# First attention: scores on row tiles of 32 partitions, fewer masked copies of the keys, units ordered by head

**Profile.** One profiled execution on the slowest core, in us unless ns is written; L12 is line 12 of the kernel. 1 busy time (PEld: TensorE's weight loads), 2 busy tenths in 40 slices (PEclk: granted clock), 3 DMA queues, 4 the chain that ended last, 5 costly groups with the idle time before them and its releaser, 6 DMA issues.

```text
span 1039.3 us, 15675 instructions
## 1 busy us (share of the span) xinstructions
PE 968.4 (93%) x4480; PEld 618.4 (60%) x4480; DVE 676.8 (65%) x2301; ACT 493.1 (47%) x1578; POOL 197.7 (19%) x319
## 2 busy tenths in 40 slices
PE   6889888888779999999999999999999999999996
PEld 4444444445534867777777768875555555675553
DVE  3999999998875445454544454225777777636675
ACT  2777877774643034444444443014555656613221
POOL 1443334441120281000000000112222222010000
PEclk9999999998969999999999999999999999999998
DMA  9400000000020000010101000011000000000000
GB/s 322 166 10 0 10 0 10 0 1 1 22 81 1 1 16 31 16 30 15 30 15 30 15 15 1 1 51 51 1 1 0 0 0 0 1 1 1 5 11 26
DMA packets 8917, 25.69 MB, mean 25 GB/s; under 512 B 1872, under 2 KB 4304, under 8 KB 8016
## 3 DMA queue, kind: packets, MB, share of 16 engines
q1 hardware_dynamic: 8880, 25.24, 7.1%
HBM read 24.18 MB, written 1.05 MB: 24 GB/s over the span
## 4 chain that ended last, share of the span: by engine, by line
PE 75%; DVE 16%; issue 6%; ACT 1%; DMA 1%; POOL 1%; DVEq 1%; SPq 0%; POOLq 0%; ACTq 0%
PE bank L838 11%; PE bank L1274 7%; PE bank L1067 6%; PE bank L844 5%; PE bank L884 5%; PE bank L1051 5%; PE bank L457 4%; PE bank L1039 3%; PE bank L1059 3%; DVE nmax L561 3%; PE bank L1074 3%; PE bank L786 3%; PE bank L876 3%; PE bank L862 3%; PE bank L776 2%
## 5 line engine op out<-in xcount | busy, mean ns | idle before, releaser
L838 PE MATMUL bank<-xT,wD 128*128 128x512 f32 x256 | 120.1, 593 | 1.1 <-ACT att L927 1.1
L286 POOL TENSOR_SCALAR vareps<-mv 128x1 f32<-128x1 f32 x48 | 13.3, 277 | 549.8 <-DVE mv L268 461.7
L987 DVE COPY big<-bank 128x256 f32 (+1 forms) x64 | 27.2, 425 | 103.6 <-PE bank L877 103.4
L934 ACT ACTIVATE E<-E,nmax 128x128 f32<-128x128 f32 (+1 forms) x128 | 57.1, 447 | 77.5 <-DVE nmax L970 77.5
L561 DVE TENSOR_REDUCE nmax<-bank 128x2 f32<-128x512 f32 x128 | 87.4, 683 | 5.9 <-PE bank L457 5.8
L516 ACT ACTIVATE csg<-bank,nmax 128x256 f32<-128x256 f32 x128 | 59.5, 469 | 36.8 <-DVE nmax L561 36.8
L1274 PE MATMUL bank<-big,xT 128*128 128x512 f32 x160 | 72.6, 596 | 0.0
L295 ACT COPY xT<-bank 128x256 f32<-128x256 f32 x32 | 11.9, 372 | 123.6 <-PE bank L241 123.6
L1140 ACT COPY PT<-bank 128x512 f32<-128x512 f32 x64 | 37.5, 585 | 68.9 <-PE bank L1059 68.9
L1067 PE MATMUL bank<-PT,kvtok 128*64 128x256 f32 x256 | 68.9, 392 | 0.7 <-ACT PT L1140 0.7
L457 PE MATMUL bank<-rope_t,PT 128*128 128x512 f32 x128 | 67.8, 611 | 1.2 <-issue 1.2
(11 more groups left out here) (221 smaller groups left out, 2224.2 us busy)
## 6 DMA issues: line engine op xcount, KB each, us to landing
wD<-in_wD SPq DMA_DIRECT2D x16, 384.0 KB, 3.0
big<-in_wF SPq DMA_DIRECT2D x1, 2560.0 KB, 8.8
big<-in_woE SPq DMA_DIRECT2D x1, 2048.0 KB, 18.0
woD<-in_woD SPq DMA_DIRECT2D x1, 2048.0 KB, 7.4
xT<-in_xT SPq DMA_DIRECT2D x1, 1024.0 KB, 4.9
wqk<-in_wqk SPq DMA_DIRECT2D x4, 256.0 KB, 2.6
woD<-in_ctxtok SPq DMA_DIRECT2D x2, 512.0 KB, 7.4
big<-in_ctxT SPq DMA_DIRECT2D x1, 1024.0 KB, 7.9
```

The source lines that it names most:

```text
L838: ins = pe.matmul(bk[:, :], wD[par][:, c % 2, k, :], xT[:, k, (c // 2) * 512:(c // 2) * 512 + 512], start=(k == 0), stop=(k == KD - 1))
L934: ins = act.activation(E2[b % 2][:, c], E2[b % 2][:, c], ACT.Exp, scale=-1.0, bias=nmax[:, b, s:s + 1], accum_out=sums[:, b, s:s + 1])
```

**Starting point.**

| what | value |
|---|---|
| time, median of 3 runs | 1038.44 us |
| span of the profiled execution | 1039.3 us |
| DVE busy, 60 to 240 us | 180.0 of 180 us |
| PE busy, 60 to 240 us | 160.4 us |
| ACT busy, 60 to 240 us | 141.9 us |
| score matmuls L457 | x256 records, 593 to 611 ns each |
| key masking L605 on POOL | 79.8 us, x128 |
| ordinary unit on DVE, start of one scaling (L575) to the next, from 134.94 to 136.39 us | 1.45 us |
| unit with a projection on PE, start of one score (138.15 us) to the next (140.09 us) | 1.94 us |
| score start (138.15 us) to the start of the projection (139.01 us) that follows it | 0.86 us |
| turn (transposes) after the output matmuls, its start (144.24 us) to the next score's (144.52 us) | 0.28 us |

**Computes.**

```python
def _L0_attn_ref(x, q1_w, k1_w, q2_w, k2_w, v_w, o_w, lambda_param):
    q1 = _heads(x @ q1_w.T, B, S)
    k1 = _heads(x @ k1_w.T, B, S)
    q2 = _heads(x @ q2_w.T, B, S)
    k2 = _heads(x @ k2_w.T, B, S)
    v = _heads(x @ v_w.T, B, S)
    scale = jnp.sqrt(jnp.float32(HEAD_DIM))
    attn1 = jax.nn.softmax(jnp.einsum('bhqd,bhkd->bhqk', q1, k1) / scale, axis=-1)
    attn2 = jax.nn.softmax(jnp.einsum('bhqd,bhkd->bhqk', q2, k2) / scale, axis=-1)
    lam = lambda_param.reshape(1, NUM_HEADS, 1, 1)
    out = jnp.einsum('bhqk,bhkd->bhqd', attn1 - lam * attn2, v)
    out = out.transpose(0, 2, 1, 3).reshape(B, S, D_MODEL)
    return out @ o_w.T
```

**Patch.** The key operand is masked once for each of the two scores, for all four heads together: 2 GpSimd operations per round instead of 8. A score matmul reads only the 32 partitions of its head, as a row tile, in both operands. The masked keys shrink from 2048 to 512 columns. Units run over the 4 heads first, then over the query halves. The wait of GpSimd for the earlier output matmuls moves from the last head's mask to the copy of the values.

```diff
--- before.py
+++ after.py
@@ -73,7 +73,7 @@
         identb = sb("identb", [P, P], BF16)
         causal = sb("causal", [P, 2 * P])
         kidx = sb("kidx", [P, SEQ])
-        rowsel = sb("rowsel", [P, 2 * GRP])
+        rowsel = sb("rowsel", [P, 2])
         cos_t = sb("cos_t", [P, SEQ])
         sin_t = sb("sin_t", [P, SEQ])
         neghalf = sb("neghalf", [P, NT])
@@ -112,7 +112,7 @@
         E4 = [E2[0][:, :], E2[1][:, :], csg[:, 0:512], csg[:, 512:1024]]
         PT = [sb(f"PT{i}", [P, 512]) for i in range(2)]
         PT0 = [att[:, i * 2048:(i + 1) * 2048].rearrange("p (j w n) -> p j w n", j=GRP, w=2) for i in (0, 1)]
-        Kz = [a.rearrange("p (j w n) -> p j w n", j=GRP, w=2) for a in (att[:, 4096:6144], rope_t[:, :])]
+        Kz = [a.rearrange("p (w n) -> p w n", w=2) for a in (att[:, 4096:4608], att[:, 4608:5120])]
         QK = PT
         Vg = [sb(f"Vg{i}", [P, 2, GRP * HD0]) for i in range(2)]
         spare = sb("spare", [P, 4])
@@ -450,12 +450,13 @@
 
             def score(r, par, u, free):
 
-                j, s = u // 2, u % 2
-                pe.wait_ge(S["a_kz"], 4 * r + j + 1)
+                j, s = u % GRP, u // GRP
+                rows = slice(32 * j, 32 * j + 32)
+                pe.wait_ge(S["a_kz"], r + 1)
                 if free is not None:
                     pe.wait_ge(S["a_ex"], free)
-                pe.matmul(bank[u % 4][:, :], QK[par][:, s * P:(s + 1) * P],
-                          Kz[par][:, j, :, :].rearrange("p w n -> p (w n)"), start=True, stop=True).then_inc(S["a_s"], 1)
+                pe.matmul(bank[u % 4][:, :], QK[par][rows, s * P:(s + 1) * P],
+                          Kz[par][rows, :, :].rearrange("p w n -> p (w n)"), start=True, stop=True).then_inc(S["a_s"], 1)
 
             pe.wait_ge(S["ld_x"], 16)
             project(0, 0, 0, 0)
@@ -534,7 +535,7 @@
             def probs(n, par, u):
 
                 act.wait_ge(S["a_tr"], n + 1)
-                act.copy(PT0[par][:, u // 2, :, (u % 2) * P:(u % 2) * P + P],
+                act.copy(PT0[par][:, u % GRP, :, (u // GRP) * P:(u // GRP) * P + P],
                          bank[4 + u % 2][:, 0:SEQ].rearrange("p (k n) -> p k n", k=2)).then_inc(S["a_pt"], 1)
 
             def body(r, par, first, look):
@@ -573,7 +574,7 @@
                     unit_max(n + 2, (u + 2) % 8)
                 dve.wait_ge(S["a_c"], 3 * n + 1)
                 dve.tensor_scalar(E4[q][:, 0:SEQ], E4[q][:, 0:SEQ], rec[:, q, 0:1], None, ALU.mult).then_inc(S["a_c"], 1)
-                dve.tensor_tensor(cc[:, q:q + 1], rec[:, q, 1:2], neglam[:, ds(g * GRP + u // 2, 1)],
+                dve.tensor_tensor(cc[:, q:q + 1], rec[:, q, 1:2], neglam[:, ds(g * GRP + u % GRP, 1)],
                                   ALU.mult).then_inc(S["a_c"], 1)
 
             def subtract(n, u):
@@ -596,15 +597,14 @@
             def keys(r, par, b, used):
 
                 pool.wait_ge(S["a_qk"], r + 1)
-                for j in range(GRP):
-                    if j == GRP - 1 and used is not None:
-                        pool.wait_ge(S["a_pv"], used)
-                    elif j == GRP - 1:
-                        pool.wait_ge(S["a_vs"], 4)
-                    for w in range(2):
-                        ins = pool.tensor_tensor(Kz[par][:, j, w, :], QK[par][:, SEQ:512],
-                                                 rowsel[:, 2 * j + w:2 * j + w + 1].broadcast_to([P, SEQ]), ALU.mult)
-                    ins.then_inc(S["a_kz"], 1)
+                for w in range(2):
+                    ins = pool.tensor_tensor(Kz[par][:, w, :], QK[par][:, SEQ:512],
+                                             rowsel[:, w:w + 1].broadcast_to([P, SEQ]), ALU.mult)
+                ins.then_inc(S["a_kz"], 1)
+                if used is not None:
+                    pool.wait_ge(S["a_pv"], used)
+                else:
+                    pool.wait_ge(S["a_vs"], 4)
                 g = r // BATCH
                 pool.tensor_copy(Vg[par][:, :, :], v0[:, ds(2 * b, 2), ds(g * GRP * HD0, GRP * HD0)]).then_inc(S["a_vg"], 1)
 
@@ -1568,9 +1568,9 @@
 
     a["causal"] = np.where(np.arange(-P, P)[None, :] > np.arange(P)[:, None], f(1e9), f(0)).astype(f)
     a["kidx"] = c(np.broadcast_to(np.arange(SEQ, dtype=f), (P, SEQ)))
-    sel = np.zeros((P, 2 * GRP), f)
-    for j in range(2 * GRP):
-        sel[HD0 * j:HD0 * j + HD0, j] = HD0 ** -0.5
+    sel = np.zeros((P, 2), f)
+    for w in range(2):
+        sel[np.arange(P) // HD0 % 2 == w, w] = HD0 ** -0.5
     a["rowsel"] = sel
     half = ROPE // 2
     inv = (f(1.0) / np.power(f(10000.0), np.arange(half, dtype=f) / f(half))).astype(f)
```

**Estimate beforehand.** The prediction took TensorE to bound the round at 13.65 us, after 7.0 + 4.4 + 2.4 = 13.8 us at full price; 15 rounds times 0.15 us saved 2.3 us, giving 1036 us, range 1020 to 1045 us.

**Outcome.** Run time went up by 18.0%.

The kernel got slower: 1227.63 us (median of 4 runs, 1227.04 to 1231.4) against 1038.51 us, ratio 1.180 (95% interval 1.176 to 1.184). The profiled execution has a span of 1229.5 us.

The account below looks back on a forecast made before the run.

Parts of the forecast that it names:

- TensorE's and VectorE's cost per round: In an attention round after the change: TensorE 13.8 us, taken as 13.65 us; VectorE alone 12.5 us.
- a dear switch of tile shape: Around each unit's score on TensorE: 0.4 us per unit, 14.3 us per round, kernel about 1046 us; slower overall 0.30.
- the switch of tile shape: On TensorE, 32-row scores between full-array transposes and projections: about 0.1 us each side plus 0.06 us of weight load.
- weight load: On TensorE at a row-tile score: 0.06 us of loading weights no longer hidden.
- Fewer maskings free VectorE: In each round, six of eight GpSimd maskings go, about 3.7 us; VectorE alone would then allow 12.5 us.
- full price: On TensorE, row tiles pay what column tiles at the output matmuls pay: 13.8 us per round, eating the whole gain.
- the guess that row tiles switch for less: On TensorE, row tiles switch a little cheaper than column tiles: 13.65 us per round instead of 13.8 us.

**Why the prediction was wrong.**

**The cause.** The change made the kernel 18% slower (1227.6 against 1038.5 us) because score matmuls of 32 rows left TensorE at 1.2 GHz for the whole attention. The granted clock there was 1.00 before and 0.50 after, with TensorE busy in all of 60 us; a round (four heads of one sequence, in eight units of one score and its follow-up work each) went from 13.80 to 26.43 us. The difference over 15 rounds is 189 us, the whole loss. With the same kernel and scores that read all 128 partitions the clock was 1.00 and the time 1014.8 us; with 64 partitions 1.00 and 1043.8 us; with 32 it is 0.50 and 1227.6 us. The full-height and the 64-row scores sum several heads, so these two measure time and aren't kernels to use. That it isn't the switches of tile shape shows with the 64-row scores, which switch as often, and with scores on four column tiles of full height, 1034.6 us at the full clock. That it isn't a slow start that was never left shows from both sides. The 64-row run began at 0.51 and was at 1.00 four microseconds later. And with full-height work put ahead of the first score of the changed kernel, the first 32-row units took 1.42 us at the full clock, and it fell all the same, 1228.8 us. And an extra matmul of 128 rows per unit, useless in itself, brought the clock back and the time down to 1100.3 us, while the same matmul on 32 rows left the clock at half, 1258.7 us. The kernel before shows the same from its side: its clock dipped to 0.59 between 36 and 40 us and was back at 1.00 between 40 and 44 us, under full-height scores.

**The step that failed.** The prediction compared TensorE's and VectorE's cost per round, all in durations taken at 2.4 GHz, and its strongest case for slower was a dear switch of tile shape, 1046 us. It never asked whether the new mix of matmuls would keep the clock at which those durations were measured. A sum of TensorE durations holds only for its clock, and here the change touched what the clock depends on. The other terms can't repair that: they moved the result by 24 and 29 us, this one by 184 us (1227.6 - 1043.8). Two of the prediction's sums on the switch of tile shape don't come out of their own terms either. About 0.1 us on each side and 0.06 us of weight load are 0.26 us, but it added 0.32 us to the ordinary unit (1.08 to 1.40 us); with 0.26 us the round would be 13.5 us and not 13.8 us. And a dear switch of 0.4 us on each of eight units makes 14.75 us per round (11.55 + 3.2), not 14.3 us.

**Fewer maskings free VectorE: right, and cheaper than put down.** The prediction said that VectorE alone would allow a round of 12.5 us, with 0.9 us lost to the two maskings that are left and the copy of the values. With full-height scores the round took 11.98 us, VectorE busy in 59.95 of 60 us: the masking slows one scaling in the round that was read (0.68 instead of 0.34 us), not the small product behind it, and the copy of the values slows nothing there. Fewer maskings, unit order and waits together are worth 24 us (ratio 0.976). The Trainium skill, SBUF — State Buffer, "SBUF: two separate sides", says that GpSimd and some of VectorE's operations share a pair of ports, which one holds for a whole instruction while the other waits. By that rule, six maskings fewer are six chances fewer to block VectorE, and the trace agrees: the scaling took 0.80 us beside the maskings before the change and 0.34 us away from them.

**The switch of tile shape: right in kind, a little too cheap.** The prediction estimated 1.40 us for an ordinary unit at full price, 2.20 us with a projection and 2.43 us with the output matmuls, and then took 13.65 us per round on the guess that row tiles switch for less. With 64-row scores, at the full clock, the units took 1.42, 2.33 and 2.41 us, a round 14.17 us against 13.80 us before. So row tiles don't switch for less, and the guess was wrong. The Trainium skill, TensorEngine Tiling (Array Packing), Key Properties, says that a change of tiling mode drains the engine. The trace agrees that a change costs time on both sides: a score gives way after 1.05 us instead of 0.86 us, and a turn (the two transposes) takes 0.37 us instead of 0.22 us. So even at the full clock TensorE would have eaten the 24 us: the 64-row run took 1043.8 us, one run, and the kernel before took 1037.7 to 1044.8 us on the same chip. The two aren't told apart, and a gain isn't shown.

**In numbers.** From 1038.5 us: 24 us less by the masks, order and waits (1014.8), 29 us more by the switches at the full clock (1043.8, one run with 64 rows), 184 us more by the clock (1227.6). The 64-row run stands in for 32 rows at the full clock here, since 32-row units at the full clock took the same 1.42 us.

**What stays open.** The runs don't show how much work of which kind TensorE needs to be granted 2.4 GHz: 64-row scores in this loop were enough, 32-row scores were not. Whether rows are counted as such, or something that goes with them, isn't shown either. Zeros in the keys alone don't do it: before the change the masked keys of a score were zero in 112 of 128 rows, and the clock was 1.00. And no run put four 32-row scores side by side. With an extra 32-row matmul that ran beside three of four scores the clock stayed at 0.50, so it isn't shown that packing row tiles keeps the clock.

**What to carry to other kernels.**

Before a matmul in a long loop is made shorter in its rows, ask what it does to TensorE's clock. At the full clock fewer rows took no less time here: a unit cost 1.08 us with 128 rows and 1.42 us with 64 or with 32, and with 32 the clock of all the other matmuls was halved too. A row tile alone between full-height matmuls costs two switches, 0.34 us per unit. Tiles on different rows can run side by side (2.63 us for the pair, 2.62 us for the score alone, both at half the clock), but no run here shows a gain from it. Ask also which parts of a change can stand alone. Here they can't: two maskings per round give the right scores only because the row tile picks the head, so the 24 us of fewer maskings weren't to be had without the tiles that cost more. And read the granted clock of the changed stretch ahead of everything else.

**What the runs showed of the hardware.**

- With scores of 32 rows, TensorE busy in 60.00 of 60 us was granted 1.2 GHz only. The Trainium skill, TensorE: Matmul & The Clock Gate, "What's actually happening", says that "the default state is throttled, and activity releases the throttle", and that the gate goes by how busy TensorE has been. Here the profile's busy share was the same, 60.00 of 60 us, at clock 0.50 with 32-row scores and at 1.00 with 64-row scores. The measurement decides: the busy share of the profile didn't foretell the clock.
- Adding a full-height matmul of 256 columns to each of 128 units made the kernel 127 us faster (1227.6 to 1100.3 us).
- At half the clock, two matmuls on different 32-row tiles started 0.01 us apart and ran side by side; on the same rows the second started 1.01 us after the first.
- At half the clock a round took 26.43 us and not 28.3 us (twice 14.17): part of the price of a switch doesn't double when the clock halves. An ordinary unit went from 1.42 to 2.62 us. Its switching, 0.34 us at the full clock, was 0.46 us at half the clock (2.62 - twice 1.08), and not 0.68 us. These two are estimates from the distances between starts.
